# Down projection two units behind its input, and a transposed context, in a decoder layer on one core

## The chip, the cores and the metric

One core of a Trainium2 chip. The time is the device time of one launch in microseconds, the median of several executions. A second kind of execution, profiled, gives the trace from which all rows below come. Engines: PE (TensorE, matrix products), DVE (VectorE), ACT (ScalarE), POOL (GpSimd), SP (SyncE, issues the DMAs here).

## What is computed

One decoder layer on x (32 sequences of 64 tokens, 512 wide, so 2048 rows) with a context of the same shape:

```
x = x + autocorrelation(layernorm(x))   # per row of 512: irfft(f * conj(f)); the 6 largest lags;
                                        # sum over them of softmax(weight) * row rolled by the lag
x = x + cross_attention(layernorm(x), ctx, mask, bias, Wq, Wk, Wv, Wo)   # 32 heads of 128
x = x + ffn(layernorm(x))               # 4-bit weights, 1376 inner columns:
                                        # gate = x Wg; up = x Wu; (gate * sigmoid(gate) * up) Wd
```

The norm subtracts each row's mean, so the constant frequency of a normed row is zero up to rounding. All of it is float32 in the reference; the kernel splits operands into a float16 high part and a float16 low part and makes three products (hi hi, hi lo, lo hi: PASSES).

## The kernel before

It is written by hand: for each engine one instruction stream in program order, with semaphores in between. Three blocks follow each other, with a barrier after each.

**Mixing** (`mixing_phase`, L118). Two streams of 256-row pieces alternate, four pieces each. `half_turns` (L226) calls `half(n, front, back, late, first)` ten times on every engine; in one half turn, one piece is in its *front* (spectrum, power, autocorrelation, the 6 top lags, softmax weights), another in its *back* (transform of the weights, product of spectra, inverse, addition to x), one is *late* (second norm, transposed into `xT`) and one *first* (first norm). The Fourier transforms are products with tables (`transform_tables`, L52): 256 cosine and 256 sine columns; since the sine at frequency 0 is zero, its column holds the highest (Nyquist) frequency. Its power must not be added to that of frequency 0: hence `nyq` (L413, L546), two more one-row products per tile with `nyq_fix` (L361), and two one-row copies (L558, L561). The context is loaded row by row, scaled by POOL (L284), split by ACT (L461) and POOL (L300) into `xsc`, transposed on PE in 128 x 128 pieces (`turn`, L332) and copied by ACT into `cT` (`out_T`, L401). `den`, the softmax's sum, is scaled on DVE (L615) and inverted (L618).

**Attention** (`attention_phase`, L645) isn't changed.

**Feed-forward** (`ffn_phase`, L1325). Four chunks of 512 rows times 11 tiles of 128 inner columns are 44 *units* (n = 11 c + j). Per unit PE makes 8 groups of two products (gate 0 to 3, up 4 to 7; each group has its own scale) into 6 PSUM banks. ACT evicts groups 0, 1, 4, 5, DVE adds 2, 3, 6, 7 to them (L1498), POOL adds the two halves of gate and of up (`whole`, L1537); ACT sigmoid, DVE two products (L1503, L1506), ACT high part (L1463), POOL low part (L1542). The down projection of a chunk runs one chunk later: in each unit of chunk c, 12 of the 132 products of chunk c - 1, tile by tile, into 2 PSUM banks; the last chunk's 132 come after the last unit. In between ACT and DVE take finished tiles out (L1469, L1510), one in units 3, 6, 9 and 11 of a chunk. The third norm of the last chunk (statistics in units 0 to 3, scale in 4, normalise in 5 and 6, split in 7, transposes in 9 and 10) lies in the first chunk, its transposes go through the down projection's banks. The `wd` tiles are loaded at the start of the block (L1390).

Of the kernel before, what the change touches and what calls it, by code (L numbers as in the profile page):

```python
# [51 lines left out]
def transform_tables():  # L52
# [10 lines left out]
    fwd[:, NF] = nyq  # L63
# [3 lines left out]
    inv[NF] = nyq  # L67
# [7 lines left out]
    nyq_fix = ((nyq - 1.0) * 2.0 ** SH_G).astype(np.float16).reshape(1, D)  # L75
    return [np.ascontiguousarray(m) for m in both] + [nyq_fix]
# [41 lines left out]
def mixing_phase(g):  # L118
# [16 lines left out]
    with ExitStack() as ctx:  # L135
# [8 lines left out]
        nyq_fix = sb("nyq_fix", [1, D], F16)  # L144

# [3 lines left out]
        idle = [g.gu_int[:, :, :, :].rearrange("p j b n -> p (j b n)")[:, k * 2048:(k + 1) * 2048] for k in range(5)]  # L149

        def stream(u):
            st = Core()
            if u == 0:

                st.raw = g.gu_raw[:, :, :].rearrange("p b n -> p (b n)").bitcast(F32).rearrange("p (t n) -> p t n", t=QT)
            else:
                st.raw = idle[4].bitcast(F32).rearrange("p (t n) -> p t n", t=QT)
# [3 lines left out]
            st.xs2, st.xsc = (idle[2 * u + k].rearrange("p (a t n) -> p a t n", a=2, t=QT) for k in range(2))  # L161
# [6 lines left out]
            st.nyq = sb(f"nyq{u}", [1, 2, QC], F16)  # L168
# [21 lines left out]
            st.correlated, st.corr_out, st.maxed, st.topped, st.exped, st.weighed, st.w_hi, st.w_lo = (  # L190
                sem(f"m{u}_{x}") for x in ("correlated", "corr_out", "maxed", "topped", "exped",
# [10 lines left out]
            st.landed, st.scaled, st.c_hi, st.c_lo, st.tc, st.tc_out = (  # L202
                sem(f"m{u}_{x}") for x in ("landed", "scaled", "c_hi", "c_lo", "tc", "tc_out"))
# [40 lines left out]
        def _(sp):  # L244
            xv = d["x"].rearrange("b s d -> (b s) d").rearrange("(t p) d -> p t d", p=P)
            cv = d["ctx_4096"].rearrange("b s d -> (b s) d").rearrange("(t p) d -> p t d", p=P)
# [4 lines left out]
            sp.dma_start(nyq_fix[:, :], d["nyq_fix"]).then_inc(s_inv, 16)  # L251
            sp.dma_start(x1[:, 2 * QT:, :], xv[:, 2 * QT:, :]).then_inc(s_x, 16)
            for u, st in enumerate(streams):
                sp.dma_start(st.raw[:, :, :], cv[:, bass.ds(first_tile(u, 0), QT), :]).then_inc(st.landed, 16)
            for c in range(NQ - 1):
                for u, st in enumerate(streams):
                    sp.wait_ge(st.c_lo, c + 1)
                    sp.dma_start(st.raw[:, :, :], cv[:, bass.ds(first_tile(u, c + 1), QT), :]).then_inc(st.landed, 16)
# [9 lines left out]
        def _(pool):  # L268
# [9 lines left out]
            def half(n, front, back, late, first):  # L278
# [27 lines left out]
        def _(pe):  # L306
# [19 lines left out]
            def half(n, front, back, late, first):  # L326
                if back:
# [4 lines left out]
                    turn(sw.low16, sw.xsc, (sw.c_hi, sw.c_lo), [cb + 1] * QT, sw.tc)  # L332
# [10 lines left out]
                if late:  # L343
                    v, cl = late
                    sl = streams[v]
                    if back:
                        pe.wait_ge(sw.tc_out, 2 * cb + 2)
                    turn(other(v).low16, sl.xs1, (sl.ln2_hi, sl.ln2_lo), [cl + 1] * QT, sl.t2)
                if front:
                    if is_turn(n, 1):  # L350
                        pe.wait_ge(s_inv, 32)
                    pe.wait_ge(st.pw_hi, cf + 1)
                    pe.wait_ge(st.pw_lo, cf + 1)
                    for t in range(QT):
                        rows = slice(t * P, (t + 1) * P)
                        for m, (a, b) in enumerate(PASSES):
                            for k in range(2):
                                pe.matmul(st.low[:, t, :], st.pw[:, a, k, rows], inv[:, b, k, :],
                                          start=(m == 0 and k == 0), stop=False)
                        for a in range(2):  # L360
                            mm = pe.matmul(st.low[:, t, :], st.nyq[0:1, a, rows], nyq_fix[0:1, :],  # L361
                                           start=False, stop=(a == 1))
                        mm.then_inc(st.correlated, 1)
                if back:
# [3 lines left out]
                    else:  # L368
                        pe.wait_ge(sw.tc_out, 2 * cb + 2)
# [21 lines left out]
        def _(act):  # L391
# [5 lines left out]
            def half(n, front, back, late, first):  # L397
                if back:
                    w, cb = back
                    sw = streams[w]  # L400
                    out_T(g.cT, sw.low16, w, cb, sw.tc, sw.tc_out)  # L401
                if front:
# [9 lines left out]
                    act.wait_ge(st.squared, BK * cf + BK)  # L412
                    act.activation(st.nyq[0:1, 0, :], st.sq[0:1, 2, :], ACT.Copy, scale=2.0 ** SH_POW)  # L413
# [32 lines left out]
                if front:  # L446
                    for t in range(1, QT):
                        correlations_out(t)
                    for t in range(QT):
                        act.wait_ge(st.topped, QT * cf + t + 1)  # L450
# [20 lines left out]
        def _(dve):  # L471
# [46 lines left out]
            def half(n, front, back, late, first):  # L518
# [25 lines left out]
                if front:  # L544
                    dve.wait_ge(st.pw_hi, cf + 1)
                    dve.scalar_tensor_tensor(st.nyq[0:1, 1, :], st.sq[0:1, 2, :], 2.0 ** SH_POW, st.nyq[0:1, 0, :],  # L546
                                             ALU.mult, ALU.subtract)
                    dve.scalar_tensor_tensor(st.pw[:, 1, :, :], st.power, 2.0 ** SH_POW, st.pw[:, 0, :, :],
                                             ALU.mult, ALU.subtract).then_inc(st.pw_lo, 1)
                if back:  # L550
# [3 lines left out]
                    dve.wait_ge(sw.parts, 4 * cb + 1)  # L554
                    dve.tensor_tensor(sw.y[:, 0:2, :], sw.ac, sw.bd, ALU.add).then_inc(sw.parts, 1)
                    dve.wait_ge(sw.parts, 4 * cb + 3)

                    dve.tensor_copy(sw.y[0:1, 0, :], sw.ac[0:1, 0, :]).then_inc(sw.mixed, 1)  # L558
                    dve.tensor_tensor(sw.y[:, 2:4, :], sw.bc, sw.ad, ALU.subtract).then_inc(sw.parts, 1)
                    dve.wait_ge(sw.parts, 4 * cb + 4)  # L560
                    dve.tensor_copy(sw.y[0:1, 2, :], sw.bd[0:1, 0, :]).then_inc(sw.mixed, 1)  # L561
# [1056 lines left out]
```

## Time and profile before

| | us |
|---|---|
| median of 3 runs | 2078.5 (2076.13 to 2080.65) |
| the profiled execution | 2077.09 |
| its span (first to last instruction) | 2075.3 |
| mixing, to the barrier | 248.9 |
| feed-forward, from its first product at 1767.3 | 308.0 |

Busy over the span: PE 1984.9 us (96%), DVE 1439.5 (69%), ACT 818.7 (39%), POOL 376.0 (18%); mean granted TensorE clock 0.987. The shares are means over three blocks that differ: the attention block keeps PE busy nearly all the time, the two others don't. So the profile is read block by block.

### The profile page before, as it was taken

The page shows a single profiled execution, that of the slowest core. Times are in us where ns is not written, and L with a number is a line of the kernel's source. Part 1 is how long each engine was busy: PE and PEld are TensorE (multiplying, and loading weights), DVE is VectorE, ACT ScalarE, POOL GpSimd, SP SyncE. Part 2 cuts the span into 40 slices and gives each one's busy share as a digit, 9 for nine tenths or more (in the row PEclk, how much of TensorE's full clock was granted, in tenths as well). Part 3 has the DMA queues.
Part 4 walks back from the last instruction along what each step waited for, and adds up shares of the span by engine and source line. Part 5 has one row for each costly group of instructions (what it writes and reads, how often), then busy time and mean ns, then how long its engine had stood idle before and what let it go on. Part 6 is the DMA issues. An engine that isn't in the chain of part 4 may idle for free. (4 is left out here: it accounts for less than half of the span.)

```text
span 2075.3 us, 39996 instructions
## 1 busy us (share of the span) xinstructions
PE 1984.9 (96%) x17296; PEld 1134.3 (55%) x17296; DVE 1439.5 (69%) x2518; ACT 818.7 (39%) x1289; POOL 376.0 (18%) x253
## 2 busy tenths in 40 slices
PE   6888799999999999999999999999999998689999
PEld 4566456555655556555655555555655565234443
DVE  5999756666666665766666666655565568899995
ACT  3566423333333333233333333333333333565652
POOL 2333110000000000000000000000000001466663
PEclk8999999999999999999999999999999999999999
DMA  4000210212112111212112121211101000100000
GB/s 152 21 21 11 64 56 11 60 28 82 52 36 65 28 60 28 60 34 76 52 41 60 28 60 28 60 34 40 52 17 52 11 12 1 56 6 16 13 19 31
DMA packets 118802, 84.81 MB, mean 41 GB/s; under 512 B 75106, under 2 KB 102499, under 8 KB 118371
## 3 DMA queue, kind: packets, MB, share of 16 engines
q1 hardware_dynamic: 118626, 82.25, 13.7%
q8 instruction: 137, 2.24, 0.4%
q14 instruction: 39, 0.31, 0.1%
HBM read 75.16 MB, written 7.08 MB: 40 GB/s over the span
## 5 line engine op out<-in xcount | busy, mean ns | idle before, releaser
L95 PE MATMUL out_ps<-wo_split,headsT 128*128 128x512 f16 x1536 | 350.6, 380 | 1.0 <-DVE x L1081 1.0
L95 PE MATMUL proj_ps<-xT,wq_split 128*128 128x512 f16 x1536 | 343.3, 380 | 4.3 <-DVE wq_split L1025 3.8
L95 PE MATMUL proj_ps<-wv_split,cT 128*128 128x256 f16 x3072 | 346.5, 273 | 0.0
L95 PE MATMUL proj_ps<-cT,wk_split 128*128 128x512 f16 x1536 | 343.7, 380 | 2.7 <-DVE qT L1033 2.5
L95 PEld LDWEIGHTS proj_ps<-wv_split,cT 128*128 128x128 f16 x3072 | 295.3, 98 | 36.6
L799 POOL TENSOR_TENSOR bias<-bias,mask 128x512 f32<-128x512 f32 x64 | 85.3, 1334 | 1064.6 <-DMA bias<-in_fside_Bx32xSxS 1064.6
L95 PEld LDWEIGHTS proj_ps<-xT,wq_split 128*128 128x128 f16 x1536 | 150.6, 98 | 186.4 <-DVE wq_split L1025 4.3
L1033 DVE SCALAR_TENSOR_TENSOR kT<-proj_ps,kT 128x512 f16<-128x512 f32 x128 | 88.6, 692 | 223.0 <-ACT kT L941 223.0
L95 PEld LDWEIGHTS proj_ps<-cT,wk_split 128*128 128x128 f16 x1536 | 147.9, 98 | 170.8 <-issue 5.3
L95 PEld LDWEIGHTS out_ps<-wo_split,headsT 128*128 128x128 f16 x1536 | 139.8, 98 | 183.1 <-DVE x L1081 43.4
L1033 DVE SCALAR_TENSOR_TENSOR v<-proj_ps,v 128x512 f16<-128x512 f32 x128 | 88.6, 692 | 166.7 <-ACT v L941 166.7
L1410 PE MATMUL group_ps<-xT,gu_int 128*128 128x512 f16 x704 | 170.0, 390 | 23.8 <-DVE part L1498 20.2
L1033 DVE SCALAR_TENSOR_TENSOR qT<-proj_ps,qT 128x512 f16<-128x512 f32 x128 | 88.4, 692 | 130.9 <-ACT qT L941 130.7
L1081 DVE SCALAR_TENSOR_TENSOR x<-out_ps,x 128x512 f32<-128x512 f32 x256 | 169.4, 683 | 0.0
L941 ACT ACTIVATE v<-proj_ps 128x512 f16<-128x512 f32 x128 | 76.5, 597 | 224.8 <-PE proj_ps L95 224.8
L941 ACT ACTIVATE kT<-proj_ps 128x512 f16<-128x512 f32 x128 | 76.4, 597 | 211.9 <-PE proj_ps L95 211.9
L1537 POOL TENSOR_TENSOR part<-part 128x512 f32<-128x512 f32 x88 | 133.9, 1521 | 111.0 <-DVE part L1498 111.0
L941 ACT ACTIVATE qT<-proj_ps 128x512 f16<-128x512 f32 x128 | 76.3, 597 | 176.9 <-PE proj_ps L95 176.8
L1410 PEld LDWEIGHTS group_ps<-xT,gu_int 128*128 128x128 f16 x704 | 66.0, 100 | 121.2 <-DVE part L1498 42.9
L1498 DVE SCALAR_TENSOR_TENSOR part<-group_ps,gu_scale,part 128x512 f32<-128x512 f32 x176 | 123.4, 741 | 6.5 <-PE group_ps L1410 3.3
L947 ACT ACTIVATE exps<-scores 128x512 f32<-128x512 f32 x64 | 40.5, 632 | 207.5 <-DVE scores L1050 207.5
L1427 PE MATMUL down_ps<-wd_split,inner 128*128 128x512 f16 x528 | 119.5, 379 | 1.2 <-POOL inner L1542 1.2
(159 smaller groups left out, 2418.5 us busy)
## 6 DMA issues: line engine op xcount, KB each, us to landing
bias<-in_fside_Bx32xSxS SPq DMA_DIRECT2D x64, 256.0 KB, 3.9
room<-in_L_xattn_Wq SPq DMA_DIRECT2D x16, 512.0 KB, 3.8
room<-in_L_xattn_Wk SPq DMA_DIRECT2D x16, 512.0 KB, 4.9
room<-in_L_xattn_Wv SPq DMA_DIRECT2D x16, 512.0 KB, 6.6
room<-in_L_xattn_Wo SPq DMA_DIRECT2D x16, 512.0 KB, 7.5
gu_raw<-in_gu_q SPq DMA_DIRECT2D x11, 512.0 KB, 4.7
out<-x SPq DMA_DIRECT2D x16, 256.0 KB, 2.0
x<-in_x SPq DMA_DIRECT2D x1, 3072.0 KB, 16.6
```

The lines of the kernel that those rows point to most:

```text
L95: mm = eng.matmul(out, lhs(a, k), rhs(b, k), start=(first and n == 0 and m == 0), stop=(last and n == end and m == len(PASSES) - 1))
L799: pool.tensor_tensor(rows, rows, mask[:, c * NG:(c + 1) * NG, :], ALU.add).then_inc(s_biasmask, 1)
L941: act.activation(proj_target(w, c, h, 0), proj_ps[:, h, :], ACT.Copy, scale=proj_scale(w)).then_inc(s_proj_hi, 1)
L947: act.activation(e[:, :, :], s[:, :, :], ACT.Exp).then_inc(s_exp, 1)
L1033: dve.scalar_tensor_tensor(proj_target(w, c, h, 1), proj_ps[:, h, :], proj_scale(w), proj_target(w, c, h, 0), ALU.mult, ALU.subtract).then ...
L1081: dve.scalar_tensor_tensor(rows, out_ps[:, t % 2, :], 2.0 ** -(SH_V + SH_W), rows, ALU.mult, ALU.add).then_inc(s_added, 1)
L1410: mm = pe.matmul(group_ps[:, p % BANKS, :], g.gu_int[:, j, b, :], xT[:, a, b % KT, c * CH:(c + 1) * CH], start=(a == 0), stop=(a == 1))
L1427: mm = pe.matmul(down_ps[:, t % 2, :], inner[:, c % 2, a, j, t * P:(t + 1) * P], wd[:, j, b, :], start=(m == 0), stop=(m == 3 * NT - 1))
L1498: dve.scalar_tensor_tensor(held(n, b), group_ps[:, (GROUPS * n + b) % BANKS, :], scale(n, b), held(n, b), ALU.mult, ALU.add).then_inc(s_dv ...
L1537: pool.tensor_tensor(held(n, b), held(n, b), held(n, b + 1), ALU.add).then_inc(s_whole, 1)
```

## The change

- `transform_tables`: the cosine column of frequency 0 now holds the Nyquist frequency; the constant frequency isn't computed any more. `nyq`, `nyq_fix`, their products and the two one-row copies go.
- The context comes as `ctx_T`, transposed by the host to (128, 4, 2048). ACT and POOL split it straight into `cT`; PE's transposes, `xsc` and `out_T(g.cT ...)` go.
- The scaling of `den` goes from DVE to ACT, ahead of the split of the context. The semaphore `maxed` is merged into `topped`.
- Feed-forward: four PSUM banks for groups and four for the four down tiles of a chunk. Down products of unit n - 2 follow in unit n, three for each tile after each two groups. `inner` is a ring of three units. ACT evicts groups 0, 1, 4; DVE adds 2, 3, 5, 6, 7 and makes one product; POOL adds the two gate halves, makes the product with the sigmoid and the low part. The norm's transposes go through two group banks, with a wait for all evictions before and for both copies out after. All four output tiles of a chunk are taken out by ACT in one unit, after the sigmoid; DVE adds them in four units.

The diff, cut to its core:

```diff
-    fwd[:, NF] = nyq
+    fwd[:, 0] = nyq
...
-    inv[NF] = nyq
+    inv[0] = nyq
...
-                    pool.tensor_tensor(st.xsc[:, 1, :, :], st.raw[:, :, :], st.xsc[:, 0, :, :],
+                    pool.tensor_tensor(g.cT[:, 1, :, tokens(u, c)], st.raw[:, :, :], g.cT[:, 0, :, tokens(u, c)],
                                        ALU.subtract).then_inc(st.c_lo, 1)
...
-                    turn(sw.low16, sw.xsc, (sw.c_hi, sw.c_lo), [cb + 1] * QT, sw.tc)
...
-                    if back:
-                        pe.wait_ge(sw.tc_out, 2 * cb + 2)
...
-                        for a in range(2):
-                            mm = pe.matmul(st.low[:, t, :], st.nyq[0:1, a, rows], nyq_fix[0:1, :],
-                                           start=False, stop=(a == 1))
...
-                    out_T(g.cT, sw.low16, w, cb, sw.tc, sw.tc_out)
...
-                    act.activation(st.nyq[0:1, 0, :], st.sq[0:1, 2, :], ACT.Copy, scale=2.0 ** SH_POW)
...
+                    act.wait_ge(st.exped, 2 * QT * (cf + 1))
+                    act.activation(st.den[:, :], st.den[:, :], ACT.Copy,
+                                   scale=2.0 ** (SH_Y + SH_G)).then_inc(st.inverted, 1)
                     act.wait_ge(st.scaled, cf + 1)
-                    act.activation(st.xsc[:, 0, :, :], st.raw[:, :, :], ACT.Copy).then_inc(st.c_hi, 1)
+                    act.activation(g.cT[:, 0, :, tokens(u, cf)], st.raw[:, :, :], ACT.Copy).then_inc(st.c_hi, 1)
...
-                    dve.scalar_tensor_tensor(st.nyq[0:1, 1, :], st.sq[0:1, 2, :], 2.0 ** SH_POW, st.nyq[0:1, 0, :],
-                                             ALU.mult, ALU.subtract)
...
-                    dve.tensor_copy(sw.y[0:1, 0, :], sw.ac[0:1, 0, :]).then_inc(sw.mixed, 1)
...
-                    dve.tensor_copy(sw.y[0:1, 2, :], sw.bd[0:1, 0, :]).then_inc(sw.mixed, 1)
...
-                    dve.wait_ge(st.exped, 2 * QT * (cf + 1))
-                    dve.tensor_scalar(st.den[:, :], st.den[:, :], 2.0 ** (SH_Y + SH_G), None,
-                                      ALU.mult).then_inc(st.inverted, 1)
...
-    BANKS = 6
+    BANKS = 4
+    ORDER = (0, 1, 2, 4, 3, 5, 6, 7)
     UNITS = NCH * NT
+    RING = 3
...
             for n in range(UNITS):
-                groups(n)
-                c, j = divmod(n, NT)
-                if n in (NT - 2, NT - 1):
-                    norm.turn(pe, n - (NT - 2))
-                if n == NT:
-                    pe.wait_ge(s_wd, 16 * NT)
-                if c > 0:
-                    down(c - 1, 12 * j, 12 * (j + 1))
-            down(NCH - 1, 0, 3 * NT * TT)
+                if n in TURNS:
+                    pe.wait_ge(s_act_out, 3 * n)
+                    pe.wait_ge(s_dve_out, 5 * n)
+                    norm.turn(pe, TURNS.index(n))
+                    pe.wait_ge(g.n_out_act, 2 * NCH + TURNS.index(n) + 1)
+                    pe.wait_ge(g.n_out_dve, 2 * NCH + TURNS.index(n) + 1)
+                for t in range(TT):
+                    group(n, 2 * t)
+                    group(n, 2 * t + 1)
+                    if n > 1:
+                        down(n - 2, t)
+            for n in (UNITS - 2, UNITS - 1):
+                for t in range(TT):
+                    down(n, t)
...
             for n in range(UNITS):
+                if n in TURNS:
+                    norm.out_act(act, TURNS.index(n))
                 group_out(n, 0)
                 group_out(n, 1)
...
                 group_out(n, 4)
...
                     inner_hi(n - 1)
...
+                sigmoid(n)
+                if c > 0 and j == 0:
+                    for t in range(TT):
+                        half_out(TT * (c - 1) + t)
...
                 group_out(n, 2)
+                if n > 0:
+                    product(n - 1)
                 group_out(n, 3)
+                group_out(n, 5)
...
-                if n > 0:
-                    product(n - 1)
+                if added_in(n) is not None:
+                    add_down(added_in(n))
                 group_out(n, 6)
                 group_out(n, 7)
...
             for n in range(UNITS):
-                whole(n, 0)
-                whole(n, 4)
                 if n > 0:
                     inner_lo(n - 1)
+                gate(n)
+                silu(n)
```

## Rows read from the trace of the kernel before

**Rows 1.** Stretches: from:to, length, busy us (instructions) by engine, clock, DMA share, GB/s

```profile
123.10:150.10 27.00, 23.87 (x205) 16.61 (x202) 25.43 (x58) 17.17 (x27) 9.91 (x5) 1.00 0.07 22
...
1767.30:1843.20 75.90, 53.60 (x224) 19.78 (x225) 69.03 (x93) 44.02 (x72) 45.20 (x33) 0.91 0.11 39
1843.20:2049.30 206.10, 204.54 (x939) 89.75 (x937) 201.58 (x211) 119.63 (x210) 140.50 (x101) 1.00 0.04 16
2049.30:2075.30 26.00, 22.19 (x102) 9.91 (x102) 2.77 (x4) 2.39 (x4) 0.00 (x0) 0.97 0.12 44
```

**Rows 2.** Timeline of a half turn: start, length, engine, line, out<-in, [idle before <-releaser]

```profile
119.68 2.13 POOL L300 TENSOR_TENSOR gu_int<-gu_int 128x1024 f16<-128x1024 f32 x1 [10.02 <-ACT gu_int L461]
119.86 1.97 DVE L615 TENSOR_SCALAR den<-den 128x2 f32<-128x2 f32 x1
...
120.00 1.07 PE L315 MATMUL low<-ident,xs 128*128 128x128 f16 x16 [0.27 <-DVE x L593]
...
121.77 2.77 POOL L284 TENSOR_SCALAR gu_raw<-gu_raw 128x1024 f32<-128x1024 f32 x1
...
121.87 0.17 DVE L618 RECIPROCAL rden<-den 128x2 f32<-128x2 f32 x1
...
122.54 0.68 DVE L625 COPY rowsT<-low 128x1024 f16<-128x1024 f16 x1
...
123.61 10.64 PE L95 MATMUL high<-rowsT,room 128*128 128x256 f16 x96
...
130.17 0.42 ACT L413 ACTIVATE nyq<-sq 1x256 f16<-1x256 f32 x1
...
131.62 2.13 POOL L290 TENSOR_TENSOR xs<-xn,xs 128x1024 f16<-128x1024 f32 x1 [7.07 <-ACT xs L418]
...
132.87 1.15 DVE L546 SCALAR_TENSOR_TENSOR nyq<-sq,nyq 1x256 f16<-1x256 f32 x1
133.71 2.91 POOL L296 TENSOR_TENSOR xs<-xn,xs 128x1024 f16<-128x1024 f32 x1
...
135.75 1.42 DVE L555 TENSOR_TENSOR sq<-corr,marked 128x512 f32<-128x512 f32 x1
...
137.21 0.28 DVE L558 COPY sq<-corr 1x256 f32<-1x256 f32 x1
```

**Rows 3.** Single lines: engine, operation, count: shortest/median/longest ns, first and last start

```profile
L1498 DVE SCALAR_TENSOR_TENSOR part<-group_ps,gu_scale,part x176: 732/739/752, 1770.1 to 2043.2; 128x512 f32<-128x512 f32 x176
...
L1506 DVE TENSOR_TENSOR inn<-inn,part x44: 691/1639/1644, 1777.0 to 2045.8; 128x512 f32<-128x512 f32 x44
...
L1537 POOL TENSOR_TENSOR part<-part x88: 1262/1657/1723, 1771.5 to 2044.0; 128x512 f32<-128x512 f32 x88
...
L1542 POOL TENSOR_TENSOR inner<-inn,inner x44: 1147/1159/1604, 1780.3 to 2048.1; 128x512 f16<-128x512 f32 x44
...
L1456 ACT ACTIVATE inn<-part x44: 619/627/638, 1775.3 to 2043.6; 128x512 f32<-128x512 f32 x44
...
L1390 SPq DMA_DIRECT2D wd_split<-wd_kept x11: 339/432/657, 1767.3 to 1772.2; - x11
...
DMA to landing us min/median/max: 2.7/4.6/5.7
```

**Rows 4.** The chain that ended last, one unit's pieces: start, length, what

```profile
1849.43 2.59 PE down_ps L1427 x12
1852.02 3.45 PE group_ps L1410 x16
```

**Rows 5.** Timeline of the third norm in the first feed-forward chunk, columns as rows 2

```profile
1792.35 0.37 DVE L1204 BATCH_NORM_AGGREGATE norm_mean_var<-norm_stats 128x2 f32<-128x6 f32 x4
...
1796.92 0.69 DVE L1503 TENSOR_TENSOR inn<-inn,part 128x512 f32<-128x512 f32 x1
...
1821.69 4.06 POOL L1223 TENSOR_TENSOR room<-room 128x2048 f16<-128x2048 f32 x1
...
1831.83 1.06 PE L1234 MATMUL down_ps<-ident,room 128*128 128x128 f16 x16
```

More of the change, by code:

```diff
@@ L73, in transform_tables @@
         both.append(np.stack([hi, lo]).reshape(2, KT, P, D).transpose(2, 0, 1, 3))
-    nyq_fix = ((nyq - 1.0) * 2.0 ** SH_G).astype(np.float16).reshape(1, D)
-    return [np.ascontiguousarray(m) for m in both] + [nyq_fix]
+    return [np.ascontiguousarray(m) for m in both]
 class Core:
@@ L148, in mixing_phase @@
         x1 = g.x1
-        idle = [g.gu_int[:, :, :, :].rearrange("p j b n -> p (j b n)")[:, k * 2048:(k + 1) * 2048] for k in range(5)]
+        idle = [g.gu_int[:, :, :, :].rearrange("p j b n -> p (j b n)")[:, k * 2048:(k + 1) * 2048] for k in range(3)]
         def stream(u):
@@ L160, in stream @@
             st.xs1 = sb(f"xs1_{u}", [P, 2, QT, D], F16)
-            st.xs2, st.xsc = (idle[2 * u + k].rearrange("p (a t n) -> p a t n", a=2, t=QT) for k in range(2))
+            st.xs2 = idle[u].rearrange("p (a t n) -> p a t n", a=2, t=QT)
             st.rowsT = sb(f"rowsT{u}", [P, 2, KT, QC], F16)
@@ L167, in stream @@
             st.pw = st.ys[:, :, 0:2, :]
-            st.nyq = sb(f"nyq{u}", [1, 2, QC], F16)
             st.corr = sb(f"corr{u}", [P, QT, D + 2])
@@ L1414, in down @@
-            def down(c, first, last):
-                for n in range(first, last):
-                    t, m = divmod(n, 3 * NT)
-                    j, pas = divmod(m, 3)
-                    tile = TT * c + t
-                    if m == 0 and tile < 2:
-                        pe.wait_ge(g.n_out_act, 2 * NCH + 2)
-                        pe.wait_ge(g.n_out_dve, 2 * NCH + 2)
-                    elif m == 0:
-                        pe.wait_ge(s_half, tile - 1)
-                    if t == 0 and pas == 0:
-                        pe.wait_ge(s_inn_lo, NT * c + j + 1)
-                    a, b = PASSES[pas]
-                    mm = pe.matmul(down_ps[:, t % 2, :], inner[:, c % 2, a, j, t * P:(t + 1) * P], wd[:, j, b, :],
-                                   start=(m == 0), stop=(m == 3 * NT - 1))
-                    if m == 3 * NT - 1:
-                        mm.then_inc(s_down, 1)
@@ L1432, in _, with group @@
-            for n in range(UNITS):
-                groups(n)
-                c, j = divmod(n, NT)
-                if n in (NT - 2, NT - 1):
-                    norm.turn(pe, n - (NT - 2))
-                if n == NT:
-                    pe.wait_ge(s_wd, 16 * NT)
-                if c > 0:
-                    down(c - 1, 12 * j, 12 * (j + 1))
-            down(NCH - 1, 0, 3 * NT * TT)
+            def group(n, at):
+                b, back = ORDER[at], at - BANKS
+                m, old = (n, ORDER[back]) if back >= 0 else (n - 1, ORDER[back + GROUPS])
+                if m >= 0 and old in ACT_GROUPS:
+                    pe.wait_ge(s_act_out, 3 * m + ACT_GROUPS.index(old) + 1)
+                elif m >= 0:
+                    pe.wait_ge(s_dve_out, 5 * m + DVE_GROUPS.index(old) + 1)
+                j, c = n % NT, n // NT
+                for a in range(2):
+                    mm = pe.matmul(group_ps[:, at % BANKS, :], g.gu_int[:, j, b, :],
+                                   xT[:, a, b % KT, c * CH:(c + 1) * CH], start=(a == 0), stop=(a == 1))
+                mm.then_inc(s_group, 1)
@@ new lines, in down @@
+            def down(n, t):
+                c, j = divmod(n, NT)
+                if t == 0:
+                    pe.wait_ge(s_inn_lo, n + 1)
+                    if c == 0:
+                        pe.wait_ge(s_wd, 16 * NT)
+                if j == 0 and c > 0:
+                    pe.wait_ge(s_half, TT * (c - 1) + t + 1)
+                for m, (a, b) in enumerate(PASSES):
+                    mm = pe.matmul(down_ps[:, t, :], inner[:, n % RING, a, t * P:(t + 1) * P], wd[:, j, b, :],
+                                   start=(j == 0 and m == 0), stop=(j == NT - 1 and m == len(PASSES) - 1))
+                if t == TT - 1 or j == NT - 1:
+                    mm.then_inc(s_down, 1)
```

183 lines of the change are left out of this document (83 added, 100 removed).

## Prediction

> **What bounds the kernel now.** I read the table of stretches first, cut at the two block boundaries and where the feed-forward part changes its character. Three things are to be seen in it [rows 1]. The mixing part (to 248.9 us) runs in half turns of 27.0 us; in the one shown DVE works 25.43 us of 27.00 and PE 23.87, so DVE sets the pace and PE is close behind. The attention part in between (to 1767.3) isn't touched by the change. The feed-forward part from 1767.3 us is in three pieces: 75.9 us for the first 11 units, in which PE has only gate and up groups and is busy 53.6 us; 206.1 us for 33 units with groups and down products, in which PE (204.54) and DVE (201.58) are both full; and 26.0 us in which the last four output tiles are multiplied with nothing beside them (DVE 2.77).
>
> Then the instructions in order of time inside one half turn [rows 2] and inside the feed-forward part [rows 5], the answers for single lines with their shortest, median and longest instruction [rows 3], and the chain that ended last [rows 4]. The chain shows what PE needs for a unit alone: 2.59 us for 12 down products and 3.45 us for 16 group products, 6.04 us. A unit now takes 206.1/33 = 6.24 us.
>
> One effect of the trace decides most prices. Some DVE instructions take turns with POOL's (I say: at the port): they last until the POOL instruction beside them ends, or hold it up. These are the ones with both operands, or a scaled copy, in SBUF: the two-element scaling of `den` at L615 takes 1.97 us and ends with POOL's L300 (119.68 + 2.13 = 121.81), and L555 takes 1.42 us and waits for L296 [rows 2]. The reciprocal at L618 takes 0.17 us inside POOL's L284, so it isn't one of these [rows 2]. DVE's group evictions (L1498), which read one operand from PSUM, stay at 732 to 752 ns, while its product L1506 is 0.69 us at best and 1.64 in the median, and POOL's L1537 1.26 at best and 1.66 in the median [rows 3].
>
> **The change, mixing part.** Per full half turn (five of them, n = 3 to 7):
> - The `nyq` copy on ACT (0.42 us [rows 2]) goes, so ACT's split for L290 and POOL's L290 start some 0.35 us earlier. DVE's L546 (1.15 us) goes too, but most of its time is the wait for L290 to end (131.62 + 2.13 = 133.75), and L548 inherits that wait. From L542 to L555 I count 0.45 us, not 1.15: L296 starts and ends that much earlier, and L555 waits for L296.
> - The two one-row copies L558 and L561 go: 0.28 us for the first [rows 2], of which some 0.2 isn't overlapped with the next, so 0.4 us; bounds 0.3 and 0.56.
> - L615 leaves DVE for ACT, which does it before the context's split; ACT is busy 17.17 us of 27 [rows 1], so there it costs nothing on the path. What is late next is not L618 but L625, which waits for PE's transposes of the next rows (120.00 + 1.07 = 121.07) where it now starts at 122.54 [rows 2]. So 1.4 us of the 1.97.
> - The 16 context transposes before the transform go; 16 others, at 120.00, take 1.07 us. But DVE's copy, for which the transform waits anyway, ends at 122.54 + 0.68 = 123.22, and the transform starts at 123.61 [rows 2]. On the path only some 0.35 us goes, because the transposes ran while DVE was still copying. The two `nyq` products per tile, ACT's two copies of the transposes to `cT` and their wait ahead of L348 lie beside DVE's work: no gain, and no loss. POOL and ACT now write `cT` directly, in the same shapes. The context's load has runs half as long, but has a whole half turn to land.
>
> Sum 2.6 us, five times 13. The edge half turns (1, 2, 8, 9) have the same terms in part; in the first nothing else runs beside the `nyq` products, in the last nothing beside the context transposes. I take 2.0 each, an estimate between the smallest term and the sum. Together **21 us**. Bounds: 12 if L548 and L555 get nothing and half of L615 comes back as waiting, 26 if L615 counts whole and the transposes more.
>
> **The change, feed-forward part.** PE's order becomes, per unit, four times (two groups, three down products of the unit two back). The 24 down products of the last two units are then all that remains at the end.
> - *A full unit.* PE needs 6.04 us [rows 4]. DVE has five evictions of 0.74 us and one product, which now meets an idle POOL: 0.69 us [rows 3], together 4.4 us instead of about 6. But the work of one unit now runs through a ring: product (DVE 0.69), high half (ACT 0.63), low half (POOL 1.16), gate sum (POOL 1.27), sigmoid (ACT 0.63), silu (POOL 1.27) and the next product, because POOL does low half, gate, silu in this order [rows 3]. Sum 5.65, and about 0.05 us at each of five handovers: 5.9 us. That is 0.1 below PE. So 6.04 us for each of the 42 units with down products: 253.7 us. POOL's price is the one without a DVE instruction at the port, for only the product takes the port and POOL waits for it; its median beside DVE, 1.66 us, is the other bound: see the rivals.
> - *The start.* Group products, evictions, a table load, gate, sigmoid and silu of unit 0, product 0 at about 8.2 us; its low half is ready at 10.7. The `wd` loads, the last issued at 1772.2 and 2.7 to 5.7 us under way [rows 3], are there at about 8 to 11. So unit 2 starts in effect at 11.2 us.
> - *What was hidden in the first chunk.* The third norm ran where PE had time. Now it stops a full pipeline. Its scale steps took from 1792.35 to 1796.92, 4.6 us [rows 5]; DVE has about 1 us to spare at that place: 3.8 us. Two normalising instructions in each of units 5 and 6 hold gate back: 1.8 us. POOL's low half of the norm is 4.06 us [rows 5] between silu and low half: 3.8. Each turn now uses group banks, so PE waits until all evictions are done (0.55), transposes (1.06 [rows 5]) and waits for the last copy out (0.75): 2.4 each, 4.8. Together 14 us; bounds 8 and 18.
> - *Chunk boundaries.* Four evictions of output tiles in a row stand on ACT ahead of the next unit's evictions, about 0.6 us each, as for ACT's other instructions on such a tile [rows 3]; they push product and PE by 1.3 to 2 us, and the four additions that follow take the port once each in front of gate. 2.8 us for each of three: 8.5; bounds 4 and 14.
> - *PE's clock.* The first chunk was at a granted clock of 0.91 and the later units at 1.00 [rows 1]. Pauses of 2 to 4 us at the norm can bring some of it back: 1.5 us.
> - *The end.* Unit 43's product, high and low half come 5.4 us after its last group, then 12 products, 2.6 us, and from the last product to the end as now, 26.0 - 22.2 = 3.8 us [rows 1]: 11.7 (5.35 + 2.6 + 3.8).
>
> Sum 11.2 + 253.7 + 14 + 8.5 + 1.5 + 11.7 = 300.6 us against 75.9 + 206.1 + 26.0 = 308.0: **7.4 us** less. The tail of 22.2 us that goes [rows 1] is largely paid back at the start, in the norm and at the boundaries.
>
> **Result.** 2077.1 (profiled execution; its span is 2075.3) less 28.4 is 2048.7. The median of the three runs is 1.4 us above the profiled execution, so 2050.
>
> **The rivals.**
> 1. *Moving work between DVE and POOL doesn't help.* Unit time stays 6.24 us, because POOL and DVE still meet at the port (additions, norm steps, a product that comes late). 42 times 0.2 is 8.4 us, the feed-forward part gains nothing, and only mixing counts: 2058. For it: the ring is only 0.1 us shorter than PE's unit. Against: the product meets an idle POOL by construction. Of the Trainium skill, Perfetto Trace Analysis, "Optimizing Scalar/DVE Operations", warns of this move: the two engines share an SBUF read port, so offloading between them might not help. By that rule the time would be this rival's 2058. The trace bears the rule out for two-operand instructions (1.64 us at L1506 beside POOL) and not for the evictions, which are the larger part of DVE's unit (739 ns). Chance 0.18.
> 2. *Slower: the ring becomes the bound.* If POOL's three instructions cost what they cost beside DVE now (1.66 twice, 1.6 for the low half [rows 3]), the ring is 5.9 + 0.39 + 0.39 + 0.45 = 7.1 us, 1.1 above PE, 46 us in 42 units: 2096. It decides from a ring of 6.04 + 28.4/42 = 6.72 us on; from 6.8 us the kernel is slower by over 0.2%. For it: three of six links are POOL's, and the contended price is the usual one in the trace. Against: nothing on DVE takes the port in these 3.7 us except additions and norm steps. 0.05.
> 3. *Mixing isn't DVE's alone.* PE is at 23.87 of 27.00. If PE's order (transform, transposes, correlation, inverse) holds the half turn at about 26, mixing gives 9: 2062. Against: the change takes 1.05 + 4 x 0.3 us from PE as well. 0.07.
> 4. *Less stands in the way.* Norm and boundaries at their lower bounds (12 instead of 22.5) and mixing 25: 2036. 0.12.
> 5. *It doesn't do what it says:* the context transposes and the constant frequency were off the path and the tail returns as start-up: within 0.2%. 0.03.
>
> **How the numbers follow.** My forecast, 2050, has 0.55; its own range is 2040 to 2057. The range for 8 in 10 takes in rivals 1, 3 and most of 4: 2034 to 2066. 0.2% is 4 us, about what a measurement of this kernel can tell from no change. Slower by more: rival 2 from a ring of 6.8 us on, 0.04. Within: rival 5 and the rest of rival 2, 0.04. Faster: all else, 0.92.
>
> **What would show it.** Mixing: half turns of about 24.4 us from one statistics block to the next, the reciprocal still 0.17 us, L625's copy waiting for PE, mixing ending near 228 us. Feed-forward: PE's 28 products per unit in 6.04 us with no wait for DVE in the middle of a chunk; POOL's gate and silu at 1.27 us and the product at 0.69; gaps in PE at the norm's scale, its low half, two turns and three boundaries, some 22 us together; 24 down products at the end instead of 102. I am wrong if POOL's instructions are near 1.6 us, if the half turn stays above 26 us, or if the gaps in PE in mid-chunk are more than 0.2 us per unit.

## Result and profile after the change

| | before | after | predicted |
|---|---|---|---|
| median, us | 2077.3 (4 runs) | 2049.6 (2047.0 to 2052.2, 4 runs) | 2050 (2034 to 2066) |
| ratio, 95% interval | | 0.9868 [0.9843, 0.9892] | |
| profiled execution, its span | 2077.1, 2075.3 | 2051.5, 2049.6 | 2048.7 (execution) |
| mixing, to its last addition | 248.9 | 230.1 (-18.8) | -21 |
| feed-forward, from its first product to the end | 308.0 | 300.7 (-7.3) | -7.4 |

Faster by 1.3%, about what was forecast, in both blocks. The profiled execution of experiment 1 ran at a granted clock of 0.557 throughout (3403 us, where its other three took 2055 to 2059) and is left out, so that kernel has no stretches to show. First the stretches that answer to [rows 1]: three half turns of mixing (n = 5, 6 and 9), then the feed-forward block cut at the third norm, at the first chunk boundary and at the last product. Columns: from:to, length, busy us (instructions) of each engine, clock, DMA share, GB/s.

```profile
113.18:137.26 24.08, 21.77 (x180) 15.54 (x180) 22.12 (x53) 14.96 (x25) 9.73 (x5) 1.00 0.07 22
137.26:162.95 25.69, 23.44 (x180) 16.33 (x180) 21.81 (x53) 14.69 (x25) 9.55 (x5) 0.93 0.08 22
209.88:230.12 20.24, 14.41 (x88) 8.34 (x88) 11.88 (x30) 4.36 (x6) 3.65 (x2) 0.83 0.17 53
...
1779.88:1833.30 53.42, 44.23 (x207) 19.80 (x208) 36.88 (x52) 23.32 (x35) 26.73 (x20) 0.90 0.00 1
1833.30:1895.82 62.52, 61.30 (x282) 26.95 (x281) 46.44 (x65) 32.09 (x55) 38.38 (x30) 1.00 0.05 18
1895.82:1907.89 12.07, 12.07 (x58) 5.47 (x57) 8.54 (x13) 6.19 (x11) 7.32 (x6) 1.00 0.01 2
1907.89:2038.75 130.86, 128.42 (x588) 56.37 (x586) 96.46 (x134) 65.89 (x111) 80.40 (x63) 1.00 0.05 17
2038.75:2049.60 10.85, 4.50 (x13) 1.42 (x12) 3.46 (x5) 3.02 (x5) 1.15 (x1) 0.82 0.26 97
```

The half turn of 27.00 us is one of 24.08; DVE's busy time fell from 25.43 to 22.12, PE's from 23.87 to 21.77. But n = 6 takes 25.69 at a granted clock of 0.93 (a mean of the two levels, 1.2 and 2.4 GHz), and the last one, n = 9, 20.24 at 0.83: it was 17.9 before, so it became longer. The kernel before has a half turn below the full clock too, n = 7:

```profile
177.05:205.37 28.32, 25.21 (x206) 17.65 (x205) 25.47 (x58) 17.16 (x27) 9.88 (x5) 0.96 0.05 19
```

In the feed-forward block two units in mid-chunk (1895.82 to 1907.89) are all PE: 12.07 of 12.07 us. The norm's stretch has 9.2 us without PE, and the end 6.4.

The timeline of the half turn n = 5 and the start of n = 6, against [rows 2]: start, length, engine, line, out<-in, [idle before <-releaser].

```profile
134.23 0.20 ACT L445 ACTIVATE den<-den 128x2 f32<-128x2 f32 x1
...
135.41 0.15 DVE L596 RECIPROCAL rden<-den 128x2 f32<-128x2 f32 x1
135.46 2.13 POOL L295 TENSOR_TENSOR cT<-gu_raw,cT 128x1024 f16<-128x1024 f32 x1 [9.62 <-ACT cT L448]
...
136.66 0.69 DVE L603 COPY rowsT<-low 128x1024 f16<-128x1024 f16 x1 [0.50 <-PE low L310]
...
137.49 12.31 PE L94 MATMUL high<-rowsT,room 128*128 128x256 f16 x96 [0.88 <-DVE rowsT L603]
```

`den` takes 0.20 us on ACT (1.97 on DVE before), the reciprocal isn't held up by POOL, and L603 (L625 before) now waits 0.50 us for PE's transposes, as the prediction named it. PE is idle 0.88 us and the transform starts. In this half turn it takes 12.31 us; in the one before, behind the same 0.88 us, it took 10.64.

The single lines of the feed-forward part, against [rows 3]: count: shortest/median/longest ns, first and last start.

```profile
L1492 DVE SCALAR_TENSOR_TENSOR part<-group_ps,gu_scale,part x220: 730/750/753, 1751.6 to 2036.1; 128x512 f32<-128x512 f32 x110
...
L1498 DVE TENSOR_TENSOR inn<-inn,part x44: 679/691/3997, 1757.0 to 2038.8; 128x512 f32<-128x512 f32 x44
...
L1530 POOL TENSOR_TENSOR part<-part x44: 1263/1272/1725, 1753.7 to 2035.5; 128x512 f32<-128x512 f32 x44
...
L1535 POOL TENSOR_TENSOR inn<-inn,part x44: 1264/1272/1281, 1755.7 to 2037.5; 128x512 f32<-128x512 f32 x44
...
L1539 POOL TENSOR_TENSOR inner<-inn,inner x44: 1152/1157/1162, 1758.5 to 2040.2; 128x512 f16<-128x512 f32 x44
...
L1502 DVE TENSOR_TENSOR x<-x,half x16: 692/1206/1210, 1849.0 to 2046.4; 128x512 f32<-128x512 f32 x16
```

Gate and silu are at 1.27 us and the product at 0.69, where POOL's sum took 1.66 and the product 1.64 in the median [rows 3]. What still takes turns is the addition of an output tile (1.21 us) and the gate next to it (1.7). The starts of the product (L1498) give the unit: 5.87 us apart where PE has slack, 6.04 where it has none, and, from one product to the next, 9.24, 7.88, 6.36, 6.40, 13.98 and 8.75 across the norm; at each boundary 7.77 once and then 6.31 four times.

### The profile page after: what moved, and what is told of

Same layout as the page of the kernel before. It is cut to its first block and busy times, and to the rows that moved or that the text cites. A ratio compares the mean times of both kernels' runs of the same rounds, so it can differ in the third digit from the quotient of the medians.

```text
span 2049.6 us, 39712 instructions
## 1 busy us (share of the span) xinstructions
PE 1968.2 (96%) x17136; PEld 1126.6 (55%) x17136; DVE 1362.5 (66%) x2486; ACT 781.6 (38%) x1229; POOL 358.7 (17%) x253
## 3 DMA queue, kind: packets, MB, share of 16 engines
q1 hardware_dynamic: 120672, 82.25, 13.9%
## 5 line engine op out<-in xcount | busy, mean ns | idle before, releaser
L1492 DVE SCALAR_TENSOR_TENSOR part<-group_ps,gu_scale,part 128x512 f32<-128x512 f32 x220 | 160.4, 747 | 72.4 <-ACT part L1443 35.6
L1395 PE MATMUL group_ps<-xT,gu_int 128*128 128x512 f16 x704 | 185.9, 385 | 8.7 <-DVE part L1492 4.8
L1410 PE MATMUL down_ps<-wd_split,inner 128*128 128x512 f16 x528 | 144.4, 385 | 5.2 <-ACT half L1462 2.5
L930 ACT ACTIVATE probs<-exps 128x512 f16<-128x512 f32 x64 | 40.3, 630 | 154.8 <-DVE exps L1041 154.8
```

Of the source, the lines that this page charges most:

```text
L930: act.activation(ps[:, c % 2, 0, :, :], e[:, :, :], ACT.Copy).then_inc(s_prob_hi, 1)
L1395: mm = pe.matmul(group_ps[:, at % BANKS, :], g.gu_int[:, j, b, :], xT[:, a, b % KT, c * CH:(c + 1) * CH], start=(a == 0), stop=(a == 1))
L1410: mm = pe.matmul(down_ps[:, t, :], inner[:, n % RING, a, t * P:(t + 1) * P], wd[:, j, b, :], start=(j == 0 and m == 0), stop=(j == NT - 1 ...
L1492: dve.scalar_tensor_tensor(held(n, b), group_tile(b), scale(n, b), held(n, b), ALU.mult, ALU.add).then_inc(s_dve_out, 1)
```

## Experiments

Each kernel was compared with the kernel before on the same chip. "Fillers" are transposes of the identity whose result nobody reads.

**1 and 2. The two parts apart.** The first kernel has `mixing_phase` and the tables of after and `ffn_phase` of before, the second the reverse; no other work is moved.

> The changed mixing part (no constant frequency, context handed over transposed, den scaled on ACT) with the feed-forward part of before. My theory, two independent gains: mixing ends near 230.1 us as in the changed kernel, feed-forward takes 308.0 us as before, 2058.5 us in all (18.8 less than before). Rival: the two parts are tied by the clock or the last half turn; then the feed-forward part is not 308 +- 1.

> The mixing part of before with the changed feed-forward part (one semaphore of the mixing part merged into another, which moves no work). My theory: mixing ends near 248.9, feed-forward takes 300.7 us, 2070 us in all (7.4 less). Rival 1 of the prediction (moving work between DVE and POOL doesn't help): 2077, feed-forward 308.

Mixing alone: 2056.5 us (median of three), ratio 0.9908 [0.9891, 0.9925]. Feed-forward alone: 2069.3, ratio 0.9963 [0.9944, 0.9982], with 300.9 us from the first product (1766.9) to the end (2067.8). The gains of the medians, 20.4 and 7.6, make 28.0, and the whole change has 27.8: the parts are independent, within the 2 us or so by which the medians scatter. Rival 1 would have left the second kernel at 2077.

**3 and 4. The parts of mixing.** First the kernel before with nothing but the transposed context:

```diff
-                    turn(sw.low16, sw.xsc, (sw.c_hi, sw.c_lo), [cb + 1] * QT, sw.tc)
...
-                    out_T(g.cT, sw.low16, w, cb, sw.tc, sw.tc_out)
```

and then the changed kernel with `den` on DVE again:

```diff
-                    act.activation(st.den[:, :], st.den[:, :], ACT.Copy,
-                                   scale=2.0 ** (SH_Y + SH_G)).then_inc(st.inverted, 1)
+                    dve.tensor_scalar(st.den[:, :], st.den[:, :], 2.0 ** (SH_Y + SH_G), None,
+                                      ALU.mult).then_inc(st.inverted, 1)
```

> The kernel before with one edit: the context comes transposed, PE's 16 context transposes per half turn and ACT's two copies of them go. My theory (DVE sets the half turn, the transposes ran while DVE was still copying): 0.35 us for each full half turn, 2 to 4 us in all, mixing ends at 245 to 247, 2074 us. Rival A (PE is on the path): 1.05 us for each of 8, 8.4 us, mixing ends near 240.5, 2069 us. Rival B (the transposes kept PE's clock up): no gain or a loss, with a granted clock below 0.97 in some half turn that had 1.00.

> The changed kernel with one edit: the two-element scaling of den is on DVE again, ahead of the reciprocal. My theory (it waits there for POOL's low half of the context, because a scaled copy in SBUF takes turns with POOL): the line lasts 1.3 to 2 us instead of 0.2, a full half turn is 1.2 to 1.4 us longer, 8 to 11 us in all, 2059 us. Rival: the instruction costs what the reciprocal costs, 0.16 us each, 1.3 us in all, 2051 us.

Both missed my theory. The context alone made the kernel **slower**, as its Rival B had it: 2087.5 us, ratio 1.0057 [1.0042, 1.0072], half turns of 28.3 to 29.6 us. `den` on DVE cost not 8 to 11 us but 19: 2068.7, ratio 0.9965 [0.9952, 0.9978], half turns of 27.09. One half turn of the first kernel as a stretch (columns as above):

```profile
94.56:124.02 29.46, 25.70 (x184) 16.94 (x184) 25.46 (x58) 15.21 (x25) 9.87 (x5) 0.90 0.06 19
```

the transform in it, from its timeline:

```profile
94.79 13.40 PE L95 MATMUL high<-rowsT,room 128*128 128x256 f16 x96 [2.29 <-DVE rowsT L619]
```

a half turn of the second kernel as a stretch:

```profile
93.52:120.62 27.10, 23.44 (x180) 16.41 (x180) 23.68 (x55) 14.56 (x24) 9.54 (x5) 0.94 0.07 21
```

and from its timeline the transform and the scaling, which waits for POOL's low half of the context (117.16 + 2.13 = 119.29):

```profile
93.75 12.31 PE L94 MATMUL high<-rowsT,room 128*128 128x256 f16 x96 [2.29 <-DVE rowsT L603]
...
117.35 1.97 DVE L593 TENSOR_SCALAR den<-den 128x2 f32<-128x2 f32 x1
```

The DVE wait is as forecast, and DVE is no busier in the first kernel than before (25.46). What is new is PE: it is idle for 2.29 us ahead of the transform, and the transform takes 13.40 or 12.31 us instead of 10.64, at a granted clock of 0.90 and 0.94. Before, the 16 context transposes stood in that pause and the clock was 1.00 in the half turn shown in [rows 1]; its timeline has them right ahead of the transform:

```profile
122.72 1.05 PE L315 MATMUL low<-ident,gu_int 128*128 128x128 f16 x16 [1.65 <-issue]
```

They don't hold it everywhere: in n = 7 before (28.32 us at 0.96) they took 1.87 us behind a pause of the same length, and the transform 11.24.

**5. Is it the clock?** `den` on DVE as in experiment 4, and 16 fillers in the 2.29 us.

```diff
                     pe.wait_ge(sw.tw_hi, cb + 1)
+                    for k in range(16):
+                        pe.transpose(sw.low16[:, 0, k % KT, (k // KT % 2) * P:(k // KT % 2 + 1) * P], g.ident[:, :], g.ident[:, :])
                     pe.wait_ge(sw.tw_lo, cb + 1)
```

> The kernel with den scaled on DVE again, and 16 transposes of the identity on PE, whose results nobody reads, between the two waits ahead of the transform, where PE was idle for 2.29 us. Theory (that idle time lets PE's clock fall: the transform took 12.31 us at a granted clock of 0.94 in the half turn, where the changed kernel has 10.64 at 1.00): with PE busy there the transform is 10.64 again and half turns of 27.09 become about 25.4, 8 to 12 us in all: 2057 to 2061 us, mixing ends at 238 to 242. Rival (the transform is long for another reason): 2068.7, as without the transposes.

2058.9 us, ratio 0.9915 [0.99, 0.9929]: 9.8 us less for work that does nothing. A stretch of little more than a half turn, and the transform from the timeline:

```profile
115.90:141.60 25.70, 22.66 (x196) 16.42 (x196) 24.20 (x55) 14.83 (x24) 9.94 (x5) 1.00 0.07 22
```

```profile
116.26 10.64 PE L94 MATMUL high<-rowsT,room 128*128 128x256 f16 x96 [1.39 <-DVE rowsT L605]
```

The transform is 10.64 us again and the full half turns 25.50 but for one of 25.83 (starts at 90.54, 116.03 and 141.54). So the 3.0 us that `den`'s place is worth in the changed kernel (27.09 - 24.08) are 1.6 of clock (27.09 - 25.50) and 1.4 of DVE's wait.

**6. The same in the kernel before**, where the context transposes stay: only `den` to ACT, the edit of experiment 4 reversed.

> The kernel before with one edit: den is scaled on ACT ahead of the split of the context, the context transposes and the constant frequency stay. Theory (the scaling itself costs the path 1.4 us in a half turn by its wait for POOL; the further 1.6 us that it is worth in the changed kernel come from PE's clock, which the context transposes hold up here): half turns of 27.0 become 25.4 to 25.8, 9 to 12 us in all, 2066 us, all at a granted clock of 1.00. Rival (the move is worth 3.0 us a half turn with the transposes too): half turns of 24.0, 2053 us.

2065.6 us, ratio 0.9952 [0.9935, 0.9969]; the half turn is 25.91 at full clock, 1.06 less than 26.97. The stretch:

```profile
93.06:118.97 25.91, 23.85 (x200) 16.55 (x200) 23.51 (x57) 17.28 (x29) 9.87 (x5) 1.00 0.06 21
```

The forecast was 25.4 to 25.8. The timeline shows what stands in the way of the full 1.4: DVE's copy ends at 93.15, but the last eight context transposes wait for POOL's low half (91.26 + 2.13 = 93.39), and the transform comes behind them, at 93.90. From the timeline:

```profile
91.26 2.13 POOL L300 TENSOR_TENSOR gu_int<-gu_raw,gu_int 128x1024 f16<-128x1024 f32 x1 [10.25 <-ACT gu_int L464]
...
92.46 0.69 DVE L625 COPY rowsT<-low 128x1024 f16<-128x1024 f16 x1 [0.50 <-PE low L315]
...
93.44 0.62 PE L315 MATMUL low<-ident,gu_int 128*128 128x128 f16 x8 [0.58 <-POOL gu_int L300]
```

**7. What is left of the clock in after:** 8 fillers in the 0.88 us.

> The changed kernel with 8 transposes of the identity on PE, whose results nobody reads, in the 0.88 us in which PE is idle ahead of the transform. Theory (the half turns with a granted clock of 0.93, n = 2 and 6, and the last with 0.83 lose their clock in such gaps): the transform of n = 6 is 10.64 again and that half turn 24.1 instead of 25.7; 2 to 4 us in all, 2046 to 2048 us. Rival: the gaps are elsewhere; no change, or up to 1 us more.

2045.4 us, ratio 0.9849 [0.9834, 0.9864], 4.2 below after. The half turn n = 6 as a stretch:

```profile
135.87:159.97 24.10, 22.22 (x188) 15.99 (x188) 22.14 (x54) 14.96 (x25) 9.76 (x5) 1.00 0.08 23
```

n = 2 fell from 26.22 to 24.73, n = 6 from 25.69 to 24.10, and the other full half turns stayed within 0.1; the last, where PE's pause ahead of the inverse isn't filled, stayed at 20.26. Of the five profiles with after's mixing part and no fillers, all have n = 2 at 26.2 to 26.8, and four have one half turn of 25.7 or 24.5 instead of 24.1 or 22.8 among n = 6, 7 and 8, not always the same one; the two with fillers have none.

**8 and 9. The ring of the feed-forward part**, first longer by a half-width POOL instruction:

```diff
                     inner_lo(n - 1)
+                    pool.tensor_tensor(spare, inn[:, (n - 1) % 2, 0:CH // 2], inn[:, (n - 1) % 2, 0:CH // 2], ALU.add)
                 gate(n)
```

then with POOL's work in another order:

```diff
-                if n > 0:
-                    inner_lo(n - 1)
                 gate(n)
+                if n > 0:
+                    inner_lo(n - 1)
                 silu(n)
```

> The changed kernel with one more POOL instruction of half the width in each feed-forward unit, behind the low half (its result is not read), about 0.65 us. Theory (low half, gate, sigmoid, silu, product and high half are a ring of 5.87 us, 0.17 below PE's 6.04): the ring is 6.5, a unit 0.48 longer, 20 us in all: 2070 us. Rival (POOL, busy 3.7 of 6.04 us, has the time): 2050 us.

> The changed kernel with POOL's gate ahead of the low half of the unit before instead of behind it. Theory: the ring becomes product, eviction of group 3, gate, low half, silu, 5.3 to 5.4 us; units in mid-chunk stay at PE's 6.04, the four units behind each boundary, now 6.31 with an addition, become 6.04; 3 to 5 us less, 2045 to 2047 us. Rival (PE sets the time everywhere): no change, 2050.

The longer ring: 2074.5 us (2070 forecast), ratio 0.9985 [0.9974, 0.9996]. The added instruction takes 0.61 us, the unit goes from 5.87 or 6.04 to 6.43, behind a boundary from 6.31 to 6.9: the ring is real and only 0.17 us shorter than PE's unit. The reordered one missed: 2053.1, ratio 0.9886 [0.987, 0.9901], 3.5 above after, of which 2.0 are in the feed-forward block (294.5 us against 292.5 from DVE's first product to the end). Mid-chunk units are 6.08 (PE's 6.04 and one group that starts 0.04 late), so there the ring had not been the bound. At a boundary the first unit fell from 7.77 to 6.91, but behind it come one of 6.27 and three of 6.52, not 6.04, and then 6.08 where after has four of 5.87. The timeline of such a unit:

```profile
1863.49 1.27 POOL L1530 TENSOR_TENSOR part<-part 128x512 f32<-128x512 f32 x1 [2.46 <-DVE part L1492]
1863.99 1.32 DVE L1502 TENSOR_TENSOR x<-x,half 128x512 f32<-128x512 f32 x1
1864.72 1.61 POOL L1539 TENSOR_TENSOR inner<-inn,inner 128x512 f16<-128x512 f32 x1
```

The addition meets POOL in the new order too: it lasts past the end of the gate (1863.49 + 1.27 = 1864.76) and holds up the low half (1.61 instead of 1.16). So the order of POOL's work doesn't take the addition out of its way; experiment 10 moves the addition.

**10 and 11. Boundaries and norm eased.** The boundaries, on ACT and on DVE:

```diff
                     inner_hi(n - 1)
+                if c > 0 and j < 2:
+                    for t in ((0, 1, 2), (3,))[j]:
+                        half_out(TT * (c - 1) + t)
...
-                    for t in range(TT):
-                        half_out(TT * (c - 1) + t)
...
-                if added_in(n) is not None:
-                    add_down(added_in(n))
                 group_out(n, 6)
                 group_out(n, 7)
+                if added_in(n) is not None:
+                    add_down(added_in(n))
```

The norm, on PE and on DVE (`norm_step` is one instruction of the scale's chain, `lo_tile` the low part of one of the four row tiles; the high part moves from unit 7 to 17):

```diff
-        TURNS = (NT - 2, NT - 1)
+        TURNS = (19, 22)
...
-                    pe.wait_ge(s_act_out, 3 * n)
-                    pe.wait_ge(s_dve_out, 5 * n)
+                    pe.wait_ge(s_dve_out, 5 * (n - 1) + 3)
                     norm.turn(pe, TURNS.index(n))
+                    down(n - 2, 0)
...
                 group_out(n, 7)
+                if n < TT:
+                    norm.statistics(dve, (n,))
+                elif n < TT + 5:
+                    for i in range(3 * (n - TT), min(3 * (n - TT) + 3, LN_LINKS - 1)):
+                        norm_step(i)
+                elif n < TT + 7:
+                    norm.normalise(dve, (2 * (n - TT - 5), 2 * (n - TT - 5) + 1))
+                elif 18 <= n < 22:
+                    norm.lo_tile(dve, n - 18)
```

> The changed kernel with the chunk boundaries eased: ACT takes three of the four finished tiles out between the high part and the sigmoid of the first unit and the fourth in the next unit, and DVE's addition stands behind the eviction of group 7 instead of ahead of group 6. Theory (a boundary costs 2.1 us: the burst on ACT makes one unit 7.76, and additions next to POOL's gate make the next four 6.31 instead of 6.04): all units near 6.04, 5 to 6 us less, 2044 us. Rival (PE waits for the later evictions in their place): 2048 to 2050.

> The changed kernel with the third norm in small pieces behind the eviction of group 7, where DVE is idle for about 1.4 us of a unit: statistics in units 0 to 3, three links of the scale in each of units 4 to 8, two rows of normalising in 9 and 10, high part in 17, low part on DVE one row in each of 18 to 21, transposes in 19 and 22, ahead of which PE waits for two banks only and behind which it makes three down products. Theory (norm and turns cost 16.4 us above seven units of 6.04, of which PE's own transposes are 2.1): 11 to 14 us less, 2036 to 2039. Rival (the pieces take turns with POOL and lengthen some 15 units by 0.3): 2041 to 2044.

Boundaries: 2044.7 us, ratio 0.9843 [0.9829, 0.9858]; every product from the tenth to the last but one follows at 6.04 or 6.05 us, across all boundaries, and from DVE's first product to the end it is 286.5 us instead of 292.5. Norm: 2037.3, ratio 0.9808 [0.9793, 0.9823]; 279.3 us instead of 292.5. The two units with turns are 7.6 and 8.7 us. Of DVE's pieces behind group 7 one lengthens a unit, to 6.76 us: the first two normalising rows, which take 1.95 us beside POOL where the next two take 0.99. The two units behind it are 5.85.

**12. All together**, with the 8 fillers of experiment 7 and 32 more in the last half turn, ahead of the inverse.

```diff
+                    if not front:
+                        for k in range(32):
+                            pe.transpose(spare[:, k % 8 * P:(k % 8 + 1) * P], g.ident[:, :], g.ident[:, :])
                     if late:
                         pe.wait_ge(sl.t2_out, 2 * cl + 2)
```

> The changed kernel with both edits of the two kernels above, 8 transposes of the identity ahead of the transform and 32 of them in the last half turn ahead of the inverse (their results are not read). Theory: the gains add: 5.5 + 12.5 + 3.5 us, and 2.4 in the last half turn, if its inverse of 7.75 us is 5.34 at full clock: about 2026. Rival for the last half turn: the inverse stays at 7.75, 2028. Rival for the whole: with the boundaries gone PE's clock or the ring takes the place, 2032 or more.

**2024.2 us** (2023.9 to 2027.1), ratio 0.9749 [0.9733, 0.9765]: 25.4 us below the changed kernel. The inverse of the last half turn, from the timeline of after and then of this kernel:

```profile
221.58 7.75 PE L94 MATMUL low<-room,ys 128*128 128x512 f16 x24 [2.45 <-DVE ys L502]
```

```profile
218.00 5.34 PE L94 MATMUL low<-room,ys 128*128 128x512 f16 x24 [0.66 <-DVE ys L508]
```

The half turn is 17.83 us (206.30 to the last addition's end at 224.13) instead of 20.24, the 2.4 of the inverse. Mixing ends 6.0 us earlier than in after and the feed-forward part is 20.3 shorter (272.2 instead of 292.5 from DVE's first product).

## Why the prediction held, and where it didn't

**Bound by DVE, full half turns.** The sum was right: 13 us forecast for n = 3 to 7, 13.8 measured (136.2 before, 122.4 after), 2.6 against 2.9 where the clock was full. That the sum comes out so near is in part luck: before lost 1.35 us of clock in n = 7, and after loses 1.6 in n = 6. At a full clock the terms fit as well: the move of `den`, priced at 1.4 us, is worth 1.42 in the changed kernel (25.50 of experiment 5 less 24.08), and the context with the constant frequency 1.46 (26.96 less 25.50), priced at 1.2; the constant frequency was not run by itself. But they aren't the price of each edit alone: `den` is worth 1.06 where the context transposes stay, and 3.0 where nothing fills PE's pause. And **the step that failed is the context transposes**: "on the path only some 0.35 us goes, because the transposes ran while DVE was still copying". On the path it nearly holds: in experiment 3 the transform starts 0.15 us behind the end of DVE's copy (93.96 + 0.68 = 94.64), where it was 0.39 [rows 2]. But the step counted only PE's time, not PE's clock. Taken out alone the transposes cost 1.3 to 2.6 us a half turn. The forecast survived because another edit of the same change shortens the pause that they had filled from 2.29 to 0.88 us, which the prediction didn't consider: luck. The Trainium skill ("TensorE: Matmul & The Clock Gate", "HAM oscillation — how this bites in real kernels") describes PE losing its clock in the pauses between bursts of products; the transform here, 12.31 us behind 2.29 us of pause and 10.64 with that pause filled, agrees.

**Edge half turns.** 8 us forecast, 5.4 measured: n = 1, 2 and 8 gave 3.2, 1.7 and 2.8, and n = 9 took 2.3 more where I had 2.0 less (n = 1 itself starts 0.4 later, which makes the 18.8). The step "in the last nothing beside the context transposes" saw that they stood alone there, and again only as work to be saved. That half turn alone is 4.3 us off, more than the 2.2 by which mixing missed. Experiment 12 splits it: 2.4 us are the inverse at the lower clock, and 1.9 are a saving that isn't there, as with the pause filled the half turn is 17.83 us, only 0.1 below before.

**A full feed-forward unit.** 6.04 us by PE, ring 5.9 and 0.1 below: measured 6.04 and 5.87, and experiment 8 shows the ring as a bound once it is longer. Rival 2, the ring at 7.1, needed POOL at its contended price; gate and silu are at 1.27. Rival 1, that the move between DVE and POOL gains nothing, didn't hold as a verdict: 7.3 us were gained. As a mechanism it does, wherever the addition meets POOL (1.21 and 1.7 us). The Trainium skill, Perfetto Trace Analysis, "Optimizing Scalar/DVE Operations", says that offloading between the two might not help because of the SBUF read port they share; the trace agrees for these meetings and not for the block as a whole.

**Start, norm, boundaries, end.** 300.6 forecast and 300.7 measured, and that they agree so closely is luck, as two misses cancel. The first down product starts at 11.0 us (11.2 forecast). The norm with its clock: 15.5 forecast, 16.4 measured, as six units of 52.6 us against 36.2. The scale cost 3.2 (3.8 forecast); low half and first turn together 7.9 instead of 6.2, because the product lasted until POOL's low half was done and the transposes behind it ran at the lower clock:

```profile
1803.91 4.08 POOL L1201 TENSOR_TENSOR room<-room 128x2048 f16<-128x2048 f32 x1
1804.53 4.00 DVE L1498 TENSOR_TENSOR inn<-inn,part 128x512 f32<-128x512 f32 x1
...
1811.65 1.87 PE L1212 MATMUL group_ps<-ident,room 128*128 128x128 f16 x16 [3.73 <-issue]
```

The boundaries: 2.1 us each (68.54 us for eleven units of 6.04), 6.1 in all (the last 1.9) against 8.5: the burst on ACT costs 1.7 and the next four units 0.27 each, the 2.8 of the forecast, but four units at 5.87 behind them win 0.7 back, which the forecast left out. So norm, clock and boundaries are 22.5 us together (16.4 and 6.1), where the forecast had 24.0 (14, 1.5 and 8.5). The end, from the last group on (2035.65 to 2049.56), took 13.9 us instead of 11.7, most of it in the last 12 down products: 4.4 us instead of 2.6, the clock again (0.82 in that stretch).

```profile
2041.39 4.37 PE L1410 MATMUL down_ps<-wd_split,inner 128*128 128x512 f16 x12 [2.50 <-POOL inner L1539]
```

The norm and boundary work need not cost that much: experiment 12 takes 20.3 us out of the block by moving the same work.

## What to carry to other kernels

Work on TensorE that hides nothing may still hold up its clock: before taking it out, look at the pause that it leaves and at what runs behind that pause, and price the pair of edits, not each. A pipeline that removes a tail makes every former filler (norm steps, tile evictions, boundary work) visible; put such work in pieces into the slot of the unit where its engine and the port are idle, here behind the eviction of group 7. Here a two-operand SBUF instruction on VectorE cost its own time (0.69 us) only where GpSimd paused, and 1.2 to 4.0 us beside it.

## What the hardware showed that was not expected

A pause of 2.29 us ahead of the transform, once per half turn, made it 1.6 to 2.9 us longer in the two kernels of experiments 3 and 4; 16 transposes of 0.066 us each, with nothing to compute, bought back 9.8 us of the whole. The length of the pause alone doesn't decide: in after, behind 0.88 us, the transform took 10.64 us in five half turns and 12.3 in two (n = 2 and 6), and ahead of the last inverse a pause of 2.53 us before the change left it at 5.34 us while one of 2.45 after the change made it 7.75:

```profile
242.76 5.34 PE L95 MATMUL low<-room,ys 128*128 128x512 f16 x24 [2.53 <-ACT ys L438]
```

What PE did ahead of the pause differs there: before, between the end of the transform and that pause, it stood idle for 0.31 us; after, for 0.74 and 1.59, each time ahead of eight transposes of the normed rows. What decides wasn't settled, as no run varied this alone; what experiments 5, 7 and 12 show is that with these pauses filled the loss was gone.
